# Blocks of v written by ScalarE from PSUM, 32 partitions at a time, in place of four transfers a row, with three buffers

**Profile.** The page is one execution under the profiler, slowest core; times in us unless marked ns, Lnnn a source line. Parts: engine busy times, 40 slices in busy tenths (PEclk is TensorE's granted clock), DMA queues, the critical chain, the costliest instruction groups (busy, mean ns, idle before and its releaser), DMA issues.

```text
span 267.8 us, 14860 instructions
## 1 busy us (share of the span) xinstructions
PE 236.6 (88%) x6439; PEld 175.5 (66%) x6439; DVE 179.2 (67%) x472; ACT 166.0 (62%) x309; POOL 175.3 (65%) x286
## 2 busy tenths in 40 slices
PE   3778798999999999999999999999999999966530
PEld 2456476767786767777777778586777777745320
DVE  6534465776677758686867777686868689887440
ACT  3452233848467684849585875868584848387842
POOL 7105254656486758777676867676878767868682
PEclk9999999999999999999999999999999999999985
DMA  4332424242323242423434242524242323230112
GB/s 114 87 102 48 133 66 117 74 102 84 88 76 94 57 122 62 134 61 94 107 89 121 81 133 63 143 53 137 57 141 60 105 47 87 64 101 2 39 40 78
DMA packets 33760, 23.20 MB, mean 87 GB/s; under 512 B 4000, under 2 KB 29600, under 8 KB 33696
## 3 DMA queue, kind: packets, MB, share of 16 engines
q1 hardware_dynamic: 33696, 22.27, 30.8%
HBM read 4.72 MB, written 4.19 MB: 33 GB/s over the span
## 4 chain that ended last, share of the span: by engine, by line
PE 69%; POOL 11%; DMA 5%; SPq 4%; issue 4%; DVE 3%; ACT 2%; POOLq 0%; ACTq 0%; DVEq 0%
PE banks L495 10%; PE banks L646 9%; PE banks L504 7%; PE banks L600 6%; PE banks L530 6%; PE banks L542 5%; PE banks L589 4%; PE banks L516 4%; PE banks L609 4%; PE banks L548 4%; SPq L185 3%; PE banks L578 3%; POOL rstd L235 3%; PE banks L564 3%; PE banks L624 3%
## 5 line engine op out<-in xcount | busy, mean ns | idle before, releaser
L268 POOL TENSOR_TENSOR state<-kv,state 128x36 f32<-128x36 f32 x48 | 26.9, 561 | 48.1 <-DVE kv L440 45.6
L387 DVE TENSOR_TENSOR A_sb<-banks,causal 128x512 f32<-128x512 f32 x64 | 39.8, 684 | 19.1 <-PE banks L495 19.1
L495 PE MATMUL banks<-q_by_j,phiT 32*32 32x128 f32 x2048 | 35.0, 279 | 4.3 <-DMA q_by_j<-phiT 2.9
L495 PEld LDWEIGHTS banks<-q_by_j,phiT 32*32 32x32 f32 x2048 | 23.5, 103 | 20.8 <-issue 18.2
L235 POOL TENSOR_TENSOR rstd<-var_eps,minus_half 128x4 f32<-128x4 f32 x32 | 34.7, 1086 | 2.7
L504 PEld LDWEIGHTS banks<-v_blocks,A_sb 128*32 128x32 f32 x2048 | 22.6, 109 | 17.4 <-issue 15.0
L290 ACT ACTIVATE x<-z,shift,rstd 128x128 f32<-128x128 f32 x64 | 26.3, 482 | 11.2 <-POOL z L279 10.0
L394 DVE BATCH_NORM_STATS2 stats<-z 128x6 f32<-128x128 f32 x128 | 27.8, 280 | 5.6 <-POOL z L279 5.0
L646 PE MATMUL banks<-xT,wT 128*128 128x512 f32 x64 | 31.4, 614 | 0.0
L418 DVE SCALAR_TENSOR_TENSOR mixed<-x1T,one_minus_mu,mu_x 128x512 f32<-128x512 f32 x16 | 12.8, 801 | 25.5 <-ACT mu_x L368 25.5
L504 PE MATMUL banks<-v_blocks,A_sb 128*32 128x36 f32 x2048 | 28.8, 200 | 1.2 <-issue 0.9
(11 more groups left out here) (65 smaller groups left out, 468.2 us busy)
## 6 DMA issues: line engine op xcount, KB each, us to landing
v_blocks<-v_blocks SPq DMA_DIRECT2D x64, 72.0 KB
state_bd<-state SPq DMA_DIRECT2D x64, 67.5 KB
x_sb<-in_L_attn_x SPq DMA_DIRECT2D x16, 256.0 KB, 3.1
q_by_j<-phiT SPq DMA_DIRECT2D x64, 64.0 KB, 2.3
out<-o_sb SPq DMA_DIRECT2D x16, 256.0 KB, 3.1
w_in<-in_L_attn_Wq SPq DMA_DIRECT2D x1, 64.0 KB, 2.6
w_in<-in_L_attn_Wk SPq DMA_DIRECT2D x1, 64.0 KB, 2.4
w_in<-in_L_attn_Wv SPq DMA_DIRECT2D x1, 64.0 KB, 2.5
```

The lines of the kernel that those rows point to most:

```text
L268: nc.gpsimd.tensor_tensor(state[:, t, 0, :], kv[:, t - 1, 0, :], state[:, t - 1, 0, :], ALU.add).then_inc(state_ready, 1)
L387: nc.vector.tensor_tensor(A_sb[:, n % 2, g, :, :, :].rearrange("p t j q -> p (t j) q"), pA[:, g, :].rearrange("p (a q) -> p a q", q=C), ca ...
L495: last = mm(pA[C * b:C * b + C, g, J * C * t:J * C * t + J * C], phiT[rows, n % 2, 1, tok:tok + C], q_by_j[rows, n % 2, :, tok:tok + C], s ...
```

**Old kernel.**

- time, median of 3: 272.39 us (270.01 to 272.84)
- profiled execution, its own time: 270.03 us
- its span in the trace: 267.8 us
- mean granted clock of TensorE: 0.984
- busy: PE, DVE, ACT, POOL: 236.6, 179.2, 166.0, 175.3 us
- PE waits for the transfer q_by_j: 2.9 us, 3 times
- v write by ACT (L348), 128x512: 16 times, mean 586 ns
- v transfers (L177): 64, of 72.0 KB each

**Reference program.**

```python
phi_q, phi_k = elu(x @ Wq.T) + 1, elu(x @ Wk.T) + 1   # per head
vh = x @ Wv.T                                         # per head
kv = einsum('bhncd,bhnce->bhnde', phi_k, vh); zk = phi_k.sum(axis=3)
S_prev, Z_prev = exclusive cumulative sums of kv, zk over the chunks n
A = tril(einsum('bhncd,bhnsd->bhncs', phi_q, phi_k))
num = A @ vh + phi_q @ S_prev
den = A.sum(-1) + phi_q @ Z_prev + EPS
x = layernorm(x + (num / den) @ Wp.T + bp)
xr, xk = mu_r * x + (1 - mu_r) * x_prev, mu_k * x + (1 - mu_k) * x_prev   # x_prev: one token back
x = layernorm(x + sigmoid(xr @ W_r.T) * (square(relu(xk @ W_k.T)) @ W_v.T))
```

**Change tried.** ACT writes all five slots from PSUM: slot 0 with all 128 partitions, then slots 1 to 4 with 32 partitions each, 512 elements a partition in every one. The transfers and their semaphore go, `v_blocks` has three buffers in place of two, and ACT waits for `kv_ps` and `av_ps` of the row three back. The column of ones of every slot is now set in the setup, by DVE, which clears the buffers one after the other. L530 waits for `v_ready` in place of `v_in`.

```diff
--- before.py
+++ after.py
@@ -58,7 +58,8 @@
         q_by_j = sb("q_by_j", [E, 2, J, T])
         k_tok = sb("k_tok", [E, TT, E])
 
-        v_blocks = sb("v_blocks", [E, 2, TT, 1 + NB, HV])
+        VB = 3
+        v_blocks = sb("v_blocks", [E, VB, TT, 1 + NB, HV])
         A_sb = sb("A_sb", [E, 2, G, TT, J, C])
 
         kv = sb("kv", [E, TT, NB, GV])
@@ -115,7 +116,7 @@
         w_ps, w_ready, mu_ready = sem("w_ps"), sem("w_ready"), sem("mu_ready")
         ones_ready, zeros_ready, head_mask = sem("ones_ready"), sem("zeros_ready"), sem("head_mask")
         x_in = (sem("x_in_even"), sem("x_in_odd"))
-        out_done, q_in, v_in, state_in = sem("out_done"), sem("q_in"), sem("v_in"), sem("state_in")
+        out_done, q_in, state_in = sem("out_done"), sem("q_in"), sem("state_in")
 
         xT_ps, z_ps, v_ps, kT_ps, A_ps = sem("xT_ps"), sem("z_ps"), sem("v_ps"), sem("kT_ps"), sem("A_ps")
         av_ps, kv_ps, yT_ps, wp_ps, x1T_ps = sem("av_ps"), sem("kv_ps"), sem("yT_ps"), sem("wp_ps"), sem("x1T_ps")
@@ -165,18 +166,10 @@
             load_x(1)
 
             for i in range(B + 8):
-                n = i - 2
+                n = i - 3
                 if live(n):
                     if n == 0:
                         sp.wait_ge(zeros_ready, 4)
-                    sp.wait_ge(v_ready, n + 1)
-                    wait(sp, av_ps, n - 1)
-                    wait(sp, v_in, NB * DMA * n)
-                    for b in range(NB):
-                        rows = slice(C * b, C * b + C)
-                        sp.dma_start(v_blocks[rows, n % 2, :, 1 + b, :], v_blocks[rows, n % 2, :, 0, :]).then_inc(v_in, DMA)
-                n = i - 3
-                if live(n):
                     sp.wait_ge(state_ready, ADDS * (n + 1))
                     wait(sp, av_ps, n - 1)
                     wait(sp, state_in, G * DMA * n)
@@ -186,6 +179,8 @@
                                      state[rows, :, :, :].rearrange("p t b n -> p (t b n)")[:, GV:NCH * GV]).then_inc(state_in, DMA)
                 n = i - 2
                 if live(n):
+                    if n == 0:
+                        sp.wait_ge(zeros_ready, 4)
                     sp.wait_ge(phi_ready, n + 1)
                     wait(sp, A_ps, n - 1)
                     wait(sp, q_in, J * DMA * n)
@@ -341,12 +336,16 @@
                 n = i
                 if live(n):
                     act.wait_ge(v_ps, n + 1)
-                    if n == 0:
-                        act.wait_ge(ones_ready, 1)
-                    wait(act, kv_ps, n - 1)
-                    wait(act, v_in, NB * DMA * (n - 1))
-                    nc.scalar.activation(v_blocks[:, n % 2, :, 0, :].rearrange("p t (h e) -> p t h e", e=V1)[:, :, :, 0:D],
-                                         pV.rearrange("p t (h e) -> p t h e", e=D), ACT.Copy).then_inc(v_ready, 1)
+                    if n < VB:
+                        act.wait_ge(ones_ready, n + 1)
+
+                    wait(act, kv_ps, n - 2)
+                    wait(act, av_ps, n - 2)
+                    for b in range(-1, NB):
+                        rows = slice(C * b, C * b + C) if b >= 0 else slice(0, E)
+                        last = nc.scalar.activation(v_blocks[rows, n % VB, :, 1 + b, :].rearrange("p t (h e) -> p t h e", e=V1)[:, :, :, 0:D],
+                                                    pV[rows, :, :].rearrange("p t (h e) -> p t h e", e=D), ACT.Copy)
+                    last.then_inc(v_ready, 1)
                 n = i - 5
                 if live(n):
                     act.wait_ge(r_ps, n + 1)
@@ -369,13 +368,21 @@
 
         @block.vector
         def _(dve):
-            nc.vector.memset(v_blocks[:, :, :, :, :], 0.0).then_inc(dve_setup, 1)
             nc.vector.memset(x1T[:, 0:1], 0.0)
-            dve.wait_ge(dve_setup, 1)
-            for r in range(2):
-                last = nc.vector.memset(v_blocks[:, r, :, 0, :].rearrange("p t (h e) -> p t h e", e=V1)[:, :, :, D:V1], 1.0)
-            last.then_inc(ones_ready, 1)
+
+            def clear_blocks(r):
+
+                nc.vector.memset(v_blocks[:, r, :, 1:1 + NB, :], 0.0).then_inc(dve_setup, 1)
+                dve.wait_ge(dve_setup, r + 1)
+                for b in range(-1, NB):
+                    rows = slice(C * b, C * b + C) if b >= 0 else slice(0, E)
+                    last = nc.vector.memset(v_blocks[rows, r, :, 1 + b, :].rearrange("p t (h e) -> p t h e", e=V1)[:, :, :, D:V1], 1.0)
+                last.then_inc(ones_ready, 1)
+
+            clear_blocks(0)
             nc.vector.memset(state_bd[:, :, :, :, :], 0.0).then_inc(zeros_ready, 2)
+            clear_blocks(1)
+            clear_blocks(2)
             dve.wait_ge(pool_setup, IDENT_DONE)
             nc.vector.tensor_reduce(own_j[:, :], ident[:, :].rearrange("p (m j) -> p j m", j=J), AX.X,
                                     ALU.add).then_inc(head_mask, 1)
@@ -502,7 +509,7 @@
                     h = J * g + j
                     for t in range(TT):
                         mm(pAV[C * t:C * t + C, g // 2, :, g % 2, V1 * j:V1 * j + V1], A_sb[:, n % 2, g, t, j, :],
-                           v_blocks[:, n % 2, t, 1:1 + NB, V1 * h:V1 * h + V1],
+                           v_blocks[:, n % VB, t, 1:1 + NB, V1 * h:V1 * h + V1],
                            start=(first and j == 0), stop=False, skip_group_check=True)
 
             def across_chunks(n):
@@ -522,13 +529,13 @@
                 n = i - 2
                 if live(n):
                     pe.wait_ge(k_tok_ready, n + 1)
-                    pe.wait_ge(v_in, NB * DMA * (n + 1))
+                    pe.wait_ge(v_ready, n + 1)
                     wait(pe, th_ready, n - 3)
                     wait(pe, z1_ready, n - 1)
                     for t in range(TT):
                         for g in range(G):
                             last = mm(pKV[C * g:C * g + C, t // 2, t % 2, :, :], k_tok[:, t, C * g:C * g + C],
-                                      v_blocks[:, n % 2, t, 0:NB, GV * g:GV * g + GV], start=True, stop=True)
+                                      v_blocks[:, n % VB, t, 0:NB, GV * g:GV * g + GV], start=True, stop=True)
                     last.then_inc(kv_ps, 1)
                 n = i - 6
                 if live(n):
```

**Estimate beforehand.** TensorE was taken to set the pace mid-kernel, with the added ScalarE writes stalling it: 272.4 + 9.8 - 2.5 = about 279.5 us, between 269 and 286. Slower by over 1% was given 0.70.

**Effect.** The edit cost 5.1% of the run time.

| | before | after |
|---|---|---|
| time, median of 4 | 272.42 us (270.01 to 272.84) | 283.8 us (283.1 to 284.45) |
| profiled execution, its own time | 270.03 us | 284.45 us |
| its span | 267.8 us | 282.7 us |
| PE waits for the v write by ACT | none | 12.9 us, 12 times |

The kernel became slower, by a ratio of 1.0514 (95% interval 1.047 to 1.0559). The ratio is taken from undisturbed executions alone, which for the kernel before are those near 270.0 us, so it lies above the ratio of the two medians.

What follows compares the result with a forecast made beforehand.

Steps and rivals of the forecast that it cites:

- The stall per row: Ahead of the transpose of x1: TensorE waits for the v writes, about 0.9 us a row, taken as 0.7 us.
- the 2.5 us put down to the shorter queue and the fill: In q_by_j waits and the fill: relief from the removed transfers, estimated at 1 to 3 us, entered as 2.5 us.
- TensorE sets the pace, the v transfers are off the path: Middle of the kernel: the chain of waits runs almost wholly through TensorE's matmuls, 14.22 us a row, without the v transfers.
- The stall stands ahead of the transpose of x1, in each row: At the transpose of x1, sharing PSUM bank 5 with v: 1.05 us of slack, then a stall of about 0.9 us.
- Four writes cost 4 x 0.48 = 1.92 us: On ScalarE: each added v write costs about 0.48 us, 32 partitions taking as long as 128; 1.92 us a row.
- The row as such would give some of it back: At the x1 writes, which waited 0.67 us for GpSimd's z: z may come earlier, leaving as little as 0.3 us.
- 14 full rows, each from 14.22 us: Over the whole kernel: a stall of 0.7 us in each of 14 full rows, +9.8 us.

**Why the prediction had the place of the stall right and its size wrong.**

The main cause: ACT reads v out of PSUM bank 5 five times a row in place of once, and the transpose of x1 needs that bank. With only the four extra writes put into the kernel before, transfers and buffers kept, the time was 282.82 us against 269.75 us. With the four writes taken out of the changed kernel it was 270.1 us. With as many instructions on ACT (busy for 204.0 us in place of 199.7 us), but placed behind the release of the bank, it was 272.48 us, and a row took 14.22 us as before.

Two steps of the prediction failed. The stall per row, put at 0.7 us, was 1.3 us in a row that nothing else had held up: the four writes took 2.28 us and not 1.92 us, and nothing came back from an earlier z. And the 2.5 us put down to the shorter queue and the fill did not come.

- **TensorE sets the pace, the v transfers are off the path.** Right. In the trace before, TensorE waits for no v transfer. Without the transfers and without the writes the ratio was 1.0015 (0.996 to 1.0071).
- **The stall stands ahead of the transpose of x1, in each row.** Right. The trace of the changed kernel has 12 waits of 12.9 us there, and a row takes 15.54 us instead of 14.22 us. The wait of the feed-forward k matmuls for what VectorE makes of mu_x, which was expected to suffer too, stayed at 2.5 us.
- **Four writes cost 4 x 0.48 = 1.92 us.** This term was too small by 0.36 us. 0.48 us was the step between two ACT instructions that both start at partition 0. In the group of five v writes the first step was 0.48 us, and the next ones, each to another start partition, were 0.58, 0.61 and 0.60 us. The whole group lasted 2.86 us against the forecast 0.58 + 1.92 = 2.50 us. With all four writes on partitions 0 to 31 it lasted 2.48 us and the time was 279.58 us. That 32 partitions take as long as 128 held: mean 585 ns against 583 ns.
- **The row as such would give some of it back, so 0.7 us and not 0.9 us, perhaps 0.3 us.** This step failed. The x1 writes had waited 0.67 us for GpSimd's z, and I took z for something that could come earlier beside TensorE, with 0.3 us left at the least (its numbers give 1.92 - 1.05 - 0.67 = 0.20 us). It can't: on GpSimd z stands behind the sums of kv, which wait for VectorE's kv, and VectorE gets to kv behind the denominators, which wait for TensorE's matmuls after that same transpose. From the start of the transpose to the start of the x1 writes it took 148.56 - 137.52 = 11.04 us before and 141.90 - 130.82 = 11.08 us after (before by the chain's start, which lies 0.07 us behind the timeline's; from the transpose's end it is 10.45 and 10.43 us). The round can be summed from the trace before, with the group's length measured after: 11.04 + 1.55 (x1 writes, from 148.56 to 150.11) + 2.86 + 0.04 (to the transpose) = 15.49 us, against 15.54 us measured. The 0.67 us had been a part of this round, which at 14.22 us had 1.05 us of slack left. Beyond that slack the added time counts in full: 2.28 us more in the group, less 1.05 us, is 1.23 us of the 1.32 us that the row grew by.
- **14 full rows, each from 14.22 us.** Also off, and in the other direction. 12 iterations have both a v write and a transpose of x1, and the undisturbed row of 14.22 us stood for all of them, while the rows before took 14.51 us on average. From the first kv matmul to the last such transpose the kernel lost 11.8 us; 9.8 us had been forecast.
- **2.5 us back from the shorter queue and the fill.** This failed. TensorE's waits for q_by_j went from 2.9 us to 3.0 us, so removing the v transfers ahead of them did not shorten them, and the change without the four writes moved the time by 0.35 us the other way (270.1 against 269.75 us), within its uncertainty. In the profiled execution the fill even grew by 2.1 us: the q and k matmuls of the second row took 3.54 us in place of 1.88 us, with a mean granted clock of 0.69 of full speed between 14.0 and 19.5 us, which is a part of the stretch at 1.2 GHz and the rest at 2.4 GHz, behind a wait of 3.06 us of TensorE for xT. Before, the clock there was 1.00 behind a wait of 2.29 us. But without the four writes it was 0.72 from 14.0 to 20.0 us, behind such a wait of 2.29 us, and the first kv matmul came 2.0 us later than before all the same; there TensorE also waited 1.12 us for phiT behind VectorE's longer setup. One trace of each kernel does not tell how much of that is chance.

Together: +7.1 us was forecast (its sum gives 279.7 us, put down as about 279.5). The measured ratio of 1.0514 is +13.9 us on 270.0 us; the medians lie 11.4 us apart. The writes by themselves, added to the kernel before, cost 13.1 us where 9.8 us were forecast, and the rest of the change gave nothing measurable where 2.5 us were.

**What to carry to other kernels.**

Before work is added to an engine that is idle a third of the time, look for who waits for the buffer it holds: four more instructions a row cost nothing in the middle rows behind the release of the PSUM bank, and 1.3 us a row ahead of it. A wait inside a row is no reserve as long as it hangs on the engine that sets the pace; follow it around once, and if it comes back to its start, its length is a floor for the row. Transfers that nobody waits for were free here: taking them away, with a longer setup in their place, gave nothing that could be measured.

**What the runs showed of the hardware.**

In these traces two ACT instructions in a row overlap when both start at partition 0, and not when the start moves. With both v writes at partition 0, of 512 elements each, the second starts 0.47 to 0.48 us behind the first, whose duration is 0.57 to 0.58 us, an overlap of about 0.1 us, for 128 partitions as for 32. When the start moves from 0 to 32, from 32 to 64, from 64 to 96, or from 96 back to 0, the next one starts 0.58 to 0.61 us behind, with no overlap: in the changed kernel 143.93, 144.51, 145.12, 145.72, and th at 146.33. From SBUF to SBUF it is the same: in the run that copied the four blocks from slot 0 they start at 146.15, 146.77, 147.41 and 148.05, steps of 0.62 to 0.64 us for durations of 0.61 to 0.63 us. No run has two instructions in a row that both start at 32, 64 or 96, so a rule of the change and one of any start other than 0 are not told apart.

The Trainium skill, page "ScalarE: Activation LUTs", section "What ACT_TABLE_LOAD costs", states that back-to-back ACTIVATEs overlap by about 93 ns; the traces agree where both start at partition 0 (about 0.1 us), and disagree where the start moves (no overlap), and there the measurement decides. The Trainium skill, page "VectorE: DVE Perf Modes", section "Two Vector instructions with no wait between them", says that a Vector instruction whose input or output starts in another group of 32 partitions than in the last one that read or wrote that memory begins only when all earlier ones have finished. The steps of 0.58 to 0.64 us here, as long as the instructions or longer, would fit such a rule on ScalarE; for VectorE no run here tests it.
